# Eight gather rounds placed inside the last attention of a four-layer kernel

## The chip, the core and the metric

The kernel runs on one core of a Trainium2 chip, as one program. Its time is the device time of one execution in microseconds, lower is better. The engines are TensorE (PE in the rows, PEld for its weight loads), VectorE (DVE), ScalarE (ACT), GpSimd (POOL) and SyncE (SP), which here only issues transfers.

## What is computed

Sixteen sequences of 128 tokens, 128 features, pass four layers, each with an attention (or a mix) and a feed-forward part. The change concerns the end of the fourth layer's attention (16 heads of 8, over the tokens and over a context of 77) and the start of its feed-forward part, which is this:

```python
def _L3_ffn_ref(x, controller, f1, bias, f2):
    B, L, d = x.shape
    t = controller.shape[1]                      # 32 tokens of a group
    grouped = x.reshape(B, L // t, t, d)
    logits = jnp.einsum('bgtd,des->bgtes', grouped, controller)   # 32 experts, 4 sets
    logits = logits + tie
    perm = (logits == jnp.max(logits, axis=-3, keepdims=True)).astype(x.dtype)
    dispatched = jnp.einsum('bgtd,bgtes->bgesd', grouped, perm)
    inner = jax.nn.relu(jnp.einsum('bgesd,desf->bgesf', dispatched, f1) + bias)
    intermediate = jnp.einsum('bgesf,esfd->bgesd', inner, f2)
    out = jnp.einsum('bgesd,bgtes->bgtd', intermediate, perm)
    return out.reshape(B, L, d)

x = x + jnp.tanh(g_xattn[3]) * _L3_xattn_ref(_layernorm(x), ctx_1024, ...)
x = x + jnp.tanh(g_ffn[3]) * _L3_ffn_ref(_layernorm(x), ...)
```

Of every 32 tokens, each of the 128 pairs of expert and set takes the one with the largest logit. `dispatched` is this choice, as a matmul of the normalised tokens with the 0/1 matrix `perm`: the gather.

## The kernel before

Every engine has its own instruction queue, written out by hand in order, and waits on semaphores. Sequences are called batches here, numbered 0 to 15; X keeps them on 128 partitions (tokens). Four batches make a group g of 0 to 3.

**The attention.** `tensor_attn3`, `vector_attn3` and `scalar_attn3` run iterations b from -2 to 16, each of eight chunks j (four heads each, over tokens for j under 4, over the context for j from 4). For each chunk TensorE computes the scores of batch b + 2, whose maxima VectorE takes (L2307), and the scores of batch b shifted by their maxima (L2091), which ScalarE exponentiates (L2400). The shifted scores go to two banks in turn, so those of chunk j wait for the exponentials of chunk j - 2. Plain scores use banks 2 and 3, and end with iteration 13. Between the chunks TensorE does the rest: the sums of batch b and the last of b - 1 (L2076, eight matmuls at a time, four side by side in columns), turns maxima for the next batch (L2119), turns the sums back (L2126), turns the output (L2135) and multiplies it (L2141); VectorE normalises and updates X. In iterations 14 and 15, which have no plain scores, TensorE also runs a matmul of nothing in front of every even chunk, a filler (`keep_busy`, L453, 512 columns in bf16).

**The feed-forward part, run ahead.** For each group: statistics of X on VectorE, reciprocal deviation on GpSimd (`rstd`), norms on VectorE (L2240), norms turned on TensorE (L2018) and copied by ScalarE (L1301), the logits (L2023), the choice in three steps on VectorE (L2249, L2251, L2253), the choice turned (L2030) and copied by ScalarE (L2369), and the gather (L2044), whose four banks VectorE (L2264) and ScalarE (L2374) copy out, two each. `tensor_ahead3`, `vector_ahead3` and `scalar_ahead3` say in which iteration and chunk a step stands. Groups 0 and 1 have their choice turned and copied in iteration 13; group 2 has its norms in iteration 14, its logits at chunk 0 of iteration 15 and its choice turned at chunk 7; group 0 is gathered at chunk 1 of iteration 16. The gathers of groups 1, 2 and 3 stand in `tensor_moe3`, behind the attention, with fillers between them, and so does all of group 3, whose last batch is only updated then.

A gather is 16 matmuls: for each batch j of the group and each 32 tokens r, the norms of those 32 partitions are the weights and the turned choice of the same 32 the columns. Four neighbours in program order have different r, so they lie in different row groups of the array, and each r has its own bank (0 to 3):

```python
for j in range(4):
    for r in range(4):
        p = slice(G3 * r, G3 * r + G3)
        m = pe.matmul(D_BANK[r][:, j::4], XN3[g][p, j, :], PT3[g][p, j, :], start=True, stop=True)
```

`first` (L2589) and `second` (L2601) are the experts' two matmuls, then come `rows` (L2618) and the combination (L2629). The weights f1 (2 MB) are loaded in one transfer when the last shifted scores are done (L2744), since they overlay the operands of the attention.

Of the kernel before, what the change touches and what calls it, by code (L numbers as in the profile page):

```python
# [27 lines left out]
G3 = 32  # L28
# [32 lines left out]
def build(nc, t):  # L61
    ctx = ExitStack()
    with ctx:
# [212 lines left out]
        f1_3 = carve("A", ([0], (ES3, F3)), 128)  # L276
        more_xn3 = carve("A", ([9216], (2, 4, D)), 128)
        more_pt3 = carve("A", ([10240], (4, ES3)), 128)
        XN3 = [xn4[:, 0, :, :], xn4[:, 1, :, :], more_xn3[:, 0, :, :], more_xn3[:, 1, :, :]]
# [9 lines left out]
        PT3 = [pt3[:, 0, :, :], pt3[:, 1, :, :], more_pt3, pt3[:, 0, :, :]]  # L289
# [1719 lines left out]
        def tensor_norms_turned3(pe, g):  # L2009
            if g == 0:  # L2010
                pe.wait_ge(prep3_done, block3(3, V3))
            elif g == 1:
                pe.wait_ge(perm3_done, 1)
            else:
                pe.wait_ge(pt3_done, g)
            pe.wait_ge(g_xn_done, 4 * (g + 17))
            for j in range(4):
                m = pe.transpose(PREP3[:, j * 128:(j + 1) * 128], XN3[g][:, j, :], ident[:, :])  # L2018
            m.then_inc(g_xnT_in_psum, 1)
# [13 lines left out]
        def tensor_gather3(pe, g):  # L2033
            pe.wait_ge(pt3_done, g + 1)
            if g == 0:
                pe.wait_ge(max3_done, 8 * B)
                pe.wait_ge(exp3_done, 8 * B)
            else:
                pe.wait_ge(d3_dve_done, 2 * g)
                pe.wait_ge(d3_act_done, 2 * g)  # L2040
            for j in range(4):
                for r in range(4):
                    p = slice(G3 * r, G3 * r + G3)
                    m = pe.matmul(D_BANK[r][:, j::4], XN3[g][p, j, :], PT3[g][p, j, :], start=True, stop=True)  # L2044
            m.then_inc(d3_in_psum, 1)
# [24 lines left out]
        def tensor_attn3(pe):  # L2070
# [23 lines left out]
            def chunks(b, j):  # L2094
# [8 lines left out]
                if not ahead and j % 2 == 0:  # L2103
                    keep_busy(pe, EXP_RING3[j % 2], 1)
# [131 lines left out]
        def vector_tile_norm3(dve, g, j):  # L2236
            if j == 0:
                dve.wait_ge(g_rstd_done, 21 + g)
                dve.wait_ge(g_xnT_in_psum, 15 + g)
            dve.tensor_scalar(XN3[g][:, j, :], X[:, 4 * g + j, :], g_mv[:, g, j, 0:1], g_rstd[:, g, j:j + 1],  # L2240
# [20 lines left out]
        def vector_gathered3(dve, g):  # L2261
            dve.wait_ge(d3_in_psum, g + 1)
# [3 lines left out]
        def vector_ahead3(dve, b, j):  # L2266
# [18 lines left out]
            if b == 14 and 1 <= j < 5:  # L2285
                vector_tile_norm3(dve, 2, j - 1)
            if b == 15 and 1 <= j < 4:
                vector_choose3(dve, 2, j - 1)
            if (b, j) == (15, 5):
                dve.wait_ge(x_updated, 6 * B + 14)  # L2290
                vector_tile_stats3(dve, 3, 0)
                vector_tile_stats3(dve, 3, 1)
            if (b, j) == (16, 1):
# [4 lines left out]
                vector_gathered3(dve, 0)  # L2298
# [67 lines left out]
        def scalar_choice3(act, g):  # L2366
            act.wait_ge(pt3_in_psum, g + 1)
            at_least(act, d3_in_psum, g - 2)
            act.activation(PT3[g].rearrange("p j e -> p (j e)"), PREP3[:, :], ACT.Copy).then_inc(pt3_done, 1)  # L2369

        def scalar_gathered3(act, g):
            act.wait_ge(d3_in_psum, g + 1)
# [3 lines left out]
        def scalar_ahead3(act, b, j):  # L2376
# [8 lines left out]
            if (b, j) == (14, 7):  # L2385
                scalar_g_xnT(act, 18, PREP3)
            if (b, j) == (15, 7):
                scalar_choice3(act, 2)
            if (b, j) == (16, 2):
                scalar_gathered3(act, 0)  # L2390
# [177 lines left out]
        def tensor_moe3(pe):  # L2568
            tensor_gather3(pe, 1)
            keep_busy(pe, bank[6], 4)  # L2570
            tensor_gather3(pe, 2)
            keep_busy(pe, bank[6], 2)
# [5 lines left out]
            tensor_gather3(pe, 3)  # L2578
            keep_busy(pe, bank[6], 2)
            pe.wait_ge(f1_loaded, 16)  # L2580
            pe.wait_ge(d3_act_done, 8)
            pe.wait_ge(d3_dve_done, 8)
            def first(r):

                for e in range(8 * r, 8 * r + 8):
                    for s_ in range(SETS3):
                        es = 8 * (SETS3 * r + s_) + e % 8
                        out = IN_BANK[r][F3 * s_:F3 * s_ + F3, (e % 8) * NG3:(e % 8 + 1) * NG3].rearrange("p (i n) -> p i n", i=4)
                        m = pe.matmul(out, f1_3[:, es, :], d3[:, :, es, :], start=True, stop=True)  # L2589
# [46 lines left out]
        def vector_moe3(dve):  # L2636
# [9 lines left out]
            vector_gathered3(dve, 3)  # L2646
# [56 lines left out]
        def _(sp):  # L2703
# [231 lines left out]
```

## Time and profile before

| | us |
|---|---|
| median of 3 runs | 683.34 |
| lowest and highest | 681.69, 683.96 |
| profiled execution | 683.96 |
| its span in the trace | 682.1 |
| iteration 14 of the attention in the trace | 609.0 to 618.5 |
| iteration 15, to the choice of group 2 turned | 618.5 to 628.0 |
| last output of the attention done | 634.3 |
| first matmul of the experts | 647.15 |

Times inside the program are counted from the span's start. A row of a timeline is one or several like instructions in a row on one engine. The chain of waits is the path that ended last, followed back from the end: each of its pieces starts when the one before has released it.

### The profile page before, as it was taken

The page shows a single profiled execution, that of the slowest core. Times are in us where ns is not written, and L with a number is a line of the kernel's source. Part 1 is how long each engine was busy: PE and PEld are TensorE (multiplying, and loading weights), DVE is VectorE, ACT ScalarE, POOL GpSimd, SP SyncE. Part 2 cuts the span into 40 slices and gives each one's busy share as a digit, 9 for nine tenths or more (in the row PEclk, how much of TensorE's full clock was granted, in tenths as well). Part 3 has the DMA queues.
Part 4 walks back from the last instruction along what each step waited for, and adds up shares of the span by engine and source line. Part 5 has one row for each costly group of instructions (what it writes and reads, how often), then busy time and mean ns, then how long its engine had stood idle before and what let it go on. Part 6 is the DMA issues. An engine that isn't in the chain of part 4 may idle for free.

```text
span 682.1 us, 14840 instructions
## 1 busy us (share of the span) xinstructions
PE 600.1 (88%) x5760; PEld 395.5 (58%) x5761; DVE 433.2 (63%) x1240; ACT 317.1 (46%) x706; POOL 212.4 (31%) x412
## 2 busy tenths in 40 slices
PE   5999999999998899736689799989999889999688
PEld 4666676666756498422556265553556556666474
DVE  3467687877877222779978766626656667762543
ACT  2536354463533343555533212311666667666344
POOL 2123434345364356420011612522235162120000
PEclk9899999999999799767799779989999999999999
DMA  9880000000000352100001051203103021001101
GB/s 288 198 273 1 1 1 1 1 9 9 1 9 19 110 154 77 50 0 0 1 1 37 1 127 53 56 1 101 30 5 106 6 79 34 6 5 61 68 4 62
DMA packets 34183, 34.94 MB, mean 51 GB/s; under 512 B 8794, under 2 KB 29826, under 8 KB 33666
## 3 DMA queue, kind: packets, MB, share of 16 engines
q1 hardware_dynamic: 31648, 31.41, 16.0%
q0 software_dynamic: 1024, 2.11, 0.9%
q8 instruction: 46, 0.75, 0.5%
q10 hardware_dynamic: 1442, 0.48, 0.3%
q14 instruction: 23, 0.19, 0.1%
HBM read 20.02 MB, written 5.26 MB: 37 GB/s over the span
## 4 chain that ended last, share of the span: by engine, by line
PE 61%; DVE 18%; issue 7%; POOL 6%; ACT 4%; DMA 3%; ACTq 0%; POOLq 0%; DVEq 0%; SPq 0%
PE bank L1722 5%; PE bank L600 5%; PE bank L2076 4%; PE bank L524 4%; PE bank L556 4%; PE bank L533 4%; PE bank L2091 3%; PE bank L453 3%; PE bank L1781 3%; POOL y_tokens L1240 2%; PE bank L543 2%; PE bank L568 2%; PE bank L2126 2%; PE bank L2618 2%; PE bank L2135 1%
## 5 line engine op out<-in xcount | busy, mean ns | idle before, releaser
L2307 DVE TENSOR_REDUCE mx<-bank 128x4 f32<-128x512 f32 (+1 forms) x128 | 73.3, 581 | 42.8 <-PE bank L2084 41.3
L2400 ACT ACTIVATE area_a<-bank 128x512 f32<-128x512 f32 (+1 forms) x128 | 74.2, 596 | 46.2 <-PE bank L2091 45.0
L955 ACT ACTIVATE area_a<-bank,beta 128x154 f32<-128x154 f32 x128 | 41.9, 412 | 75.0 <-PE bank L524 75.0
L453 PE MATMUL bank<-ones_b 128*128 128x512 bf16 x176 | 54.1, 401 | 3.2 <-DVE X L1881 0.9
L1043 POOL TENSOR_TENSOR area_a<-area_a,rs 128x512 f32<-128x512 f32 (+1 forms) x48 | 40.8, 878 | 49.5 <-DVE rs L759 49.5
L600 PEld LDWEIGHTS bank<-area_a 128*128 128x128 f32 x320 | 39.5, 191 | 18.4 <-ACT area_a L948 9.7
L600 PE MATMUL bank<-area_a 128*128 128x128 f32 x320 | 46.4, 285 | 0.0
L524 PE MATMUL bank<-ctx_flat,area_a 128*128 128x154 f32 x256 | 42.7, 303 | 0.2 <-ACT area_a L955 0.2
L1722 PE MATMUL bank<-area_a 128*128 128x512 f32 x80 | 42.6, 662 | 0.0
L524 PEld LDWEIGHTS bank<-ctx_flat,area_a 128*128 128x128 f32 x256 | 37.7, 196 | 7.9 <-issue 7.3
L556 PE MATMUL bank<-area_a,xnT 128*128 128x512 f32 (+1 forms) x96 | 41.6, 515 | 0.0
L1280 POOL TENSOR_TENSOR g_veps<-g_mv,eps 128x4 f32<-128x4 f32 x17 | 3.4, 200 | 114.8 <-DVE g_mv L1275 78.4
L765 DVE COPY area_a<-bank 128x512 f32<-128x512 f32 (+1 forms) x32 | 17.8, 556 | 26.4 <-PE bank L543 21.0
L533 PE MATMUL bank<-area_a,ctx_flat 128*64 128x512 f32 x128 | 34.3, 617 | 0.0
L2482 POOL CAST mcol<-mx 128x16 bf16<-128x16 f32 x32 | 5.4, 201 | 84.8 <-DVE mx L2307 84.8
L928 ACT ACTIVATE area_a<-area_a 128x512 f32<-128x512 f32 (+1 forms) x48 | 28.1, 587 | 6.6 <-DVE area_a L747 6.6
L1027 POOL TENSOR_TENSOR ln_veps<-ln_mv,eps 128x1 f32<-128x1 f32 x32 | 6.4, 199 | 77.2 <-DVE ln_mv L723 77.1
L1890 ACT ACTIVATE area_a<-bank 128x512 f32<-128x512 f32 x20 | 11.9, 597 | 39.4 <-PE bank L1722 39.4
L948 ACT ACTIVATE area_a<-bank 128x512 f32<-128x512 f32 (+1 forms) x48 | 26.3, 551 | 8.0 <-PE bank L568 7.9
L453 PEld LDWEIGHTS bank<-ones_b 128*128 128x128 bf16 x176 | 15.5, 102 | 22.9 <-issue 10.4
L568 PEld LDWEIGHTS bank<-ident,area_a 128*128 128x128 f32 x160 | 18.8, 142 | 15.1 <-issue 15.1
L568 PE MATMUL bank<-ident,area_a 128*128 128x128 f32 x160 | 25.7, 278 | 1.7 <-ACT area_a L948 1.7
(368 smaller groups left out, 1452.2 us busy)
## 6 DMA issues: line engine op xcount, KB each, us to landing
area_a<-xn_area SPq DMA_DIRECT2D x48, 128.0 KB, 2.5
area_b<-in_w SPq DMA_DIRECT2D x16, 256.0 KB, 4.7
f<-in_f SPq DMA_DIRECT2D x1, 2048.0 KB
area_a<-in_f SPq DMA_DIRECT2D x1, 2048.0 KB, 8.5
area_b<-xn_area SPq DMA_DIRECT2D x6, 308.0 KB, 5.5
area_a<-in_rows SPq DMA_DIRECT2D x10, 128.0 KB, 2.8
x_slots<-xn_area SPq DMA_DIRECT2D x1, 1032.0 KB, 7.3
area_a<-x_slots SPq DMA_DIRECT2D x8, 129.0 KB, 2.2
```

What stands on the lines that cost most here:

```text
L453: pe.matmul(psum[:, 0:n], ones_b[:, :], ones_b[:, :].unsqueeze(1).to_broadcast([128, n // 128, 128]), start=True, stop=True)
L524: m = pe.matmul(dst[:, (h - lo) * 2 * T:(h - lo + 1) * 2 * T], G0[:, h, :], ctx_flat[:, 2 * g * T:(2 * g + 2) * T], start=True, stop=True)
L533: m = pe.matmul(dst[64 * r:64 * r + 64, :], ctx_flat[:, b * T:b * T + 64], wvo0[:, 8 * n + r:8 * n + 8:2, :], start=True, stop=True)
L556: pe.matmul(S0[c][:, 0:n * w], xnT[:, b % 2, :], kk0[:, b // 2 % 2, lo:hi, (b % 2) * T + t0:(b % 2) * T + t1], start=False, stop=True).the ...
L568: m = pe.transpose(T0[c % 2][:, i * 128:(i + 1) * 128], flat(part), ident[:, :])
L600: m = pe.matmul(WO, eT0[:, i, :], vv0[:, b % 2, i, :], start=(i == 0), stop=(i == 9))
L928: act.activation(probs0(b, c), probs0(b, c), ACT.Exp, scale=DK0 ** -0.5).then_inc(exp_done, 1)
L955: m = act.activation(kk0[:, g % 2, h, :], src[:, (h - lo) * 2 * T:(h - lo + 1) * 2 * T], ACT.Identity, bias=beta0[:, h:h + 1])
L1043: pool.tensor_tensor(e, e, rs0[:, b % 2, lo:hi].unsqueeze(2).to_broadcast([128, hi - lo, SLOTS0[c][1] - SLOTS0[c][0]]), ALU.mult).then_inc ...
L1722: m = pe.matmul(SETS2[n % 2][a][:, :], w13_2[:, a, PAIRS2[n % 5], :], xnT2[:, n // 5, :], start=True, stop=True)
L2307: dve.tensor_reduce(mx3[:, b % 2, aux, heads3(half, 1 - odd)], SCORES_RING3[j % 2][:, 0:4 * n].rearrange("p (h k) -> p h k", k=n), AX.X, A ...
L2400: act.activation((ea3 if aux else em3)[:, heads3(half, odd), :], EXP_RING3[j % 2][0:T if aux else 128, :].rearrange("p (h q) -> p h q", q= ...
```

## The change

Of group 0 all four r, and of group 1 likewise, are no longer gathered as a whole but in rounds of one r each: four matmuls (j of 0 to 3) whose operands lie in the same 32 partitions, into bank 2 or 3 in turn. Six rounds follow chunks 0 to 5 of iteration 14, two follow chunks 0 and 1 of iteration 15. VectorE copies each round out, at the chunk after it. A round waits for the copy of the round before the last. The fillers of iterations 14 and 15 are gone. The steps of group 2 stand later: norms at chunk 6 of iteration 14, norms turned at chunk 2 of iteration 15, logits at chunk 4, choice at chunk 5. Its gather, whole, takes the place of group 0's. Behind the attention, gathers 1 and 2 are gone and ten fillers stand there. Norms and turned choices have two places each again instead of three or four, so those of groups 2 and 3 wait for the rounds that read the place before. f1 is loaded in two parts, experts' columns 0 to 47 into the room that came free.

```diff
-        def tensor_gather3(pe, g):
+        def tensor_gather3(pe, g, rounds, first_bank):
+            for j in range(4):
+                for r in rounds:
+                    p = slice(G3 * r, G3 * r + G3)
+                    m = pe.matmul(D_BANK[first_bank + r - rounds[0]][:, j::4], xn4[p, g % 2, j, :], pt3[p, g % 2, j, :],
+                                  start=True, stop=True)
+            m.then_inc(d3_in_psum, 1)
+
+        def tensor_gather_round3(pe, g, r):
+            if r == 0:
+                pe.wait_ge(pt3_done, g + 1)
+                if g == 0:
+                    pe.wait_ge(max3_done, 8 * B)
+            at_least(pe, d3_dve_done, 4 * g + r - 1)
+            tensor_gather3(pe, g, (r,), 2 + r % 2)
+
+        def tensor_gather_whole3(pe, g):
             pe.wait_ge(pt3_done, g + 1)
+            pe.wait_ge(d3_dve_done, 8 + 2 * (g - 2))
+            at_least(pe, d3_act_done, 2 * (g - 2))
+            tensor_gather3(pe, g, (0, 1, 2, 3), 0)
...
-            if (b, j) == (14, 5):
+            if b == 14 and j < 6:
+                tensor_gather_round3(pe, j // 4, j % 4)
+            if b == 15 and j < 2:
+                tensor_gather_round3(pe, 1, 2 + j)
+            if (b, j) == (15, 2):
                 tensor_norms_turned3(pe, 2)
-            if (b, j) == (15, 0):
+            if (b, j) == (15, 4):
                 tensor_expert_logits3(pe, 2)
...
             if (b, j) == (16, 1):
-                tensor_gather3(pe, 0)
+                tensor_gather_whole3(pe, 2)
...
-                if not ahead and j % 2 == 0:
-                    keep_busy(pe, EXP_RING3[j % 2], 1)
...
+        def vector_gathered_round3(dve, g, r):
+            dve.wait_ge(d3_in_psum, 4 * g + r + 1)
+            dve.tensor_copy(d3_view(g, r), D_BANK[2 + r % 2][:, :].rearrange("p (e j) -> p e j", j=4)).then_inc(d3_dve_done, 1)
...
-            if b == 14 and 1 <= j < 5:
-                vector_tile_norm3(dve, 2, j - 1)
-            if b == 15 and 1 <= j < 4:
-                vector_choose3(dve, 2, j - 1)
+            if b == 14 and 1 <= j < 7:
+                vector_gathered_round3(dve, (j - 1) // 4, (j - 1) % 4)
+            if (b, j) == (14, 6):
+                for u in range(4):
+                    vector_tile_norm3(dve, 2, u)
+            if b == 15 and 1 <= j < 3:
+                vector_gathered_round3(dve, 1, j + 1)
             if (b, j) == (15, 5):
+                for step in range(3):
+                    vector_choose3(dve, 2, step)
...
-            tensor_gather3(pe, 1)
-            keep_busy(pe, bank[6], 4)
-            tensor_gather3(pe, 2)
-            keep_busy(pe, bank[6], 2)
+            keep_busy(pe, bank[6], 10)
...
-            vector_gathered3(dve, 1)
             for j in range(4):
                 vector_tile_norm3(dve, 3, j)
-            vector_gathered3(dve, 2)
...
-            scalar_gathered3(act, 1)
-            scalar_gathered3(act, 2)
...
+                sp.wait_ge(sT3_in_psum, 8 * 12)
+                sp.dma_start(f1_early, t["f1_3"][:, 0:F1_EARLY, :]).then_inc(f1_loaded, 16)
                 sp.wait_ge(sT3_in_psum, 8 * B)
-                sp.dma_start(f1_3, t["f1_3"]).then_inc(f1_loaded, 16)
+                sp.dma_start(f1_late, t["f1_3"][:, F1_EARLY:ES3, :]).then_inc(f1_loaded, 16)
```

TensorE's queue in iteration 14 before, from chunk 0. L453 is a filler, L2091 a chunk's shifted scores, L2018 the norms of group 2 turned.

```order
1609 L453 MATMUL bank<-ones_b 128x512
1610 L2091 MATMUL bank<-area_a 128x128 x4
1611 L2076 MATMUL bank<-area_a,area_b 32x128 x8
1612 L2091 MATMUL bank<-area_a 128x128 x4
1613 L453 MATMUL bank<-ones_b 128x512
1614 L2091 MATMUL bank<-area_a 128x128 x4
1615 L2119 MATMUL bank<-ident_b,mcol 128x128
1616 L2091 MATMUL bank<-area_a 128x128 x4
1617 L2126 MATMUL bank<-ident,area_a 128x128 x8
1618 L453 MATMUL bank<-ones_b 128x512
1619 L2091 MATMUL bank<-area_a,area_b 77x128 x8
1620 L2018 MATMUL bank<-ident,area_a 128x128 x4
```

The same place in the changed kernel, whose lines are numbered a little higher: L2098 is the shifted scores, L2032 a round of the gather, L2131 the sums turned back.

```order
1609 L2098 MATMUL bank<-area_a 128x128 x4
1610 L2083 MATMUL bank<-area_a,area_b 32x128 x8
1611 L2032 MATMUL bank<-area_a,xn 128x128 x4
1612 L2098 MATMUL bank<-area_a 128x128 x4
1613 L2032 MATMUL bank<-area_a,xn 128x128 x4
1614 L2098 MATMUL bank<-area_a 128x128 x4
1615 L2124 MATMUL bank<-ident_b,mcol 128x128
1616 L2032 MATMUL bank<-area_a,xn 128x128 x4
1617 L2098 MATMUL bank<-area_a 128x128 x4
1618 L2131 MATMUL bank<-ident,area_a 128x128 x8
1619 L2032 MATMUL bank<-area_a,xn 128x128 x4
1620 L2098 MATMUL bank<-area_a,area_b 77x128 x4
```

A round stands behind each chunk, where a filler stood in front of every second one, and the norms of group 2 have left the iteration.

TensorE's queue behind the attention before, from the last output (L2141) on. L2044 is a whole gather.

```order
1651 L2141 MATMUL bank<-wo,oT 128x128
1652 L2044 MATMUL bank<-area_a,xn 128x128 x16
1653 L453 MATMUL bank<-ones_b 128x512 x4
1654 L2044 MATMUL bank<-area_a 128x128 x16
1655 L453 MATMUL bank<-ones_b 128x512 x2
1656 L2018 MATMUL bank<-ident,area_a 128x128 x4
1657 L2023 MATMUL bank<-xnT,ctrl 128x512
```

And in the changed kernel, where L2146 is the last output, L451 a filler, L1294 the norms turned and L2018 the logits.

```order
1653 L2146 MATMUL bank<-wo,oT 128x128
1654 L451 MATMUL bank<-ones_b 128x512 x10
1655 L1294 MATMUL bank<-ident,xn 128x128 x4
1656 L2018 MATMUL bank<-xnT,ctrl 128x512
1657 L451 MATMUL bank<-ones_b 128x512 x5
1658 L2025 MATMUL bank<-ident,xn_area 128x128 x4
```

Both gathers left this place; the norms of group 3 are now the first thing that TensorE waits for there.

## Rows read from the trace of the kernel before

**Rows 1.** The page: the chain that ended last, by engine.

```profile
PE 61%; DVE 18%; issue 7%; POOL 6%; ACT 4%; DMA 3%; ACTq 0%; POOLq 0%; DVEq 0%; SPq 0%
```

**Rows 2.** Busy time by stage: from and to, length, then each engine (instructions).

```profile
core 0: us, PE busy (x) PEld busy (x) DVE busy (x) ACT busy (x) POOL busy (x), PEclk, DMA share, GB/s
609.00:618.49 9.49, 8.66 (x123) 5.69 (x120) 2.11 (x9) 6.24 (x13) 0.84 (x4) 1.00 0.03 6
618.49:627.96 9.47, 8.67 (x106) 5.32 (x103) 3.32 (x9) 5.31 (x11) 0.00 (x0) 1.00 0.01 2
...
639.05:647.15 8.10, 4.79 (x46) 2.40 (x47) 3.68 (x6) 2.29 (x5) 0.00 (x0) 1.00 0.01 3
```

**Rows 3.** Chain, iteration 14 (start, duration, what); then TensorE's timeline [wait before].

```profile
609.07 0.32 PE bank L453
609.39 0.33 PE bank L2091 x4
609.72 0.57 PE bank L2076 x16
...
611.27 0.16 PE bank L2119
...
611.79 1.11 PE bank L2126 x8
...
614.11 0.14 issue
...
615.43 0.64 PE bank L2135 x4
...
617.57 0.42 PE bank L2141 x2
...
614.25 0.63 PE L2018 MATMUL bank<-ident,area_a 128*128 128x128 f32 x4 [0.79 <-DVE area_a L2240]
```

**Rows 4.** Chain and TensorE's lines: pieces of four matmuls' worth of f32 columns.

```profile
150.85 0.89 PE bank L600 x8
...
152.97 1.09 PE bank L600 x8
...
619.78 1.06 PE bank L2023 x2
...
634.29 1.15 PE bank L2044 x32
...
644.48 1.22 PE bank L2044 x32
...
L2044 PEld LDWEIGHTS bank<-area_a x64: 181/187/187, 636.8 to 645.3; 32*128 32x128 f32 x64
```

**Rows 5.** Timeline of VectorE: two copies of a gather, one step of a choice.

```profile
635.46 1.29 DVE L2264 COPY area_a<-bank 128x512 f32<-128x512 f32 x2 [0.24 <-PE bank L2044]
...
641.67 0.69 DVE L2251 TENSOR_REDUCE gmax<-tmp 128x16 f32<-128x512 f32 x1
```

**Rows 6.** Timelines behind the attention, of ScalarE, GpSimd, VectorE and TensorE.

```profile
628.43 0.60 ACT L2369 ACTIVATE area_a<-bank 128x512 f32<-128x512 f32 x1 [0.84 <-PE bank L2030]
...
639.05 0.60 ACT L1301 ACTIVATE xnT<-bank 128x512 f32<-128x512 f32 x1
...
635.58 1.01 POOL L1281 TENSOR_TENSOR g_rstd<-g_veps,minus_half 128x4 f32<-128x4 f32 x1
...
636.66 1.11 DVE L2240 TENSOR_SCALAR area_a<-X,g_mv,g_rstd 128x128 f32<-128x128 f32 x4
...
638.40 0.60 PE L2018 MATMUL bank<-ident,area_a 128*128 128x128 f32 x4
```

**Rows 7.** The page, DMA issues: the load of f1, KB, us to landing.

```profile
area_a<-in_f SPq DMA_DIRECT2D x1, 2048.0 KB, 8.5
```

**Rows 8.** TensorE in one microsecond (busy, granted clock); its timeline [wait before].

```profile
663.00:664.00 1.00, 1.00 (x7) 0.50 0.08 16
...
662.63 1.94 PE L2618 MATMUL bank<-ident,area_b 128*128 128x128 f32 x8 [1.49 <-DVE area_b L2655]
```

More of the change, by code:

```diff
@@ L275, in build @@
         D3_PLACE = (2, 3, 0, 1)
[L276 to L279, printed above, removed]
+        F1_EARLY = 48
+        f1_early = carve("A", ([9216], (F1_EARLY, F3)), 128)
+        f1_late = carve("A", ([0], (ES3 - F1_EARLY, F3)), 128)
         in3 = carve("A", ([4096], (E3, NG3)), 128)
@@ L288, in build @@
         pt3 = carve("A", ([19048], (2, 4, ES3)), 128)
-        PT3 = [pt3[:, 0, :, :], pt3[:, 1, :, :], more_pt3, pt3[:, 0, :, :]]
         rows3 = carve("A", ([6144], (2, 4, D)), 128)
@@ L2015, in tensor_norms_turned3 @@
                 pe.wait_ge(pt3_done, g)
[L2016 to L2019, printed above, removed]
+            tensor_g_xnT(pe, g + 16, PREP3)
         def tensor_expert_logits3(pe, g):
@@ L2031, in tensor_choice_turned3 @@
             m.then_inc(pt3_in_psum, 1)
-        def tensor_gather3(pe, g):
-            pe.wait_ge(pt3_done, g + 1)
[L2035 to L2045, printed above, removed]
+        def tensor_gather3(pe, g, rounds, first_bank):
[13 more added lines that the diff above has]
+        def tensor_gather_whole3(pe, g):
+            pe.wait_ge(pt3_done, g + 1)
+            pe.wait_ge(d3_dve_done, 8 + 2 * (g - 2))
+            at_least(pe, d3_act_done, 2 * (g - 2))
+            tensor_gather3(pe, g, (0, 1, 2, 3), 0)
         def tensor_ahead3(pe, b, j):
@@ L2238, in vector_tile_norm3 @@
                 dve.wait_ge(g_rstd_done, 21 + g)
+                at_least(dve, d3_in_psum, 4 * (g - 1) if g >= 2 else 0)
                 dve.wait_ge(g_xnT_in_psum, 15 + g)
-            dve.tensor_scalar(XN3[g][:, j, :], X[:, 4 * g + j, :], g_mv[:, g, j, 0:1], g_rstd[:, g, j:j + 1],
+            dve.tensor_scalar(xn4[:, g % 2, j, :], X[:, 4 * g + j, :], g_mv[:, g, j, 0:1], g_rstd[:, g, j:j + 1],
                               ALU.subtract, ALU.mult).then_inc(g_xn_done, 1)
@@ L2297, in vector_ahead3 @@
                     vector_tile_moments3(dve, 3, u)
-                vector_gathered3(dve, 0)
+                vector_gathered_whole3(dve, 2)
         def vector_attn3(dve):
@@ L2367, in scalar_choice3 @@
             act.wait_ge(pt3_in_psum, g + 1)
-            at_least(act, d3_in_psum, g - 2)
-            act.activation(PT3[g].rearrange("p j e -> p (j e)"), PREP3[:, :], ACT.Copy).then_inc(pt3_done, 1)
+            at_least(act, d3_in_psum, 4 * (g - 1) if g >= 2 else 0)
+            act.activation(pt3[:, g % 2, :, :].rearrange("p j e -> p (j e)"), PREP3[:, :], ACT.Copy).then_inc(pt3_done, 1)
         def scalar_gathered3(act, g):
-            act.wait_ge(d3_in_psum, g + 1)
+            act.wait_ge(d3_in_psum, g + 7)
             for r in (0, 1):
@@ L2384, in scalar_ahead3 @@
                 scalar_choice3(act, 1)
-            if (b, j) == (14, 7):
+            if (b, j) == (15, 3):
                 scalar_g_xnT(act, 18, PREP3)
@@ L2389, in scalar_ahead3 @@
             if (b, j) == (16, 2):
-                scalar_gathered3(act, 0)
+                scalar_gathered3(act, 2)
         def scalar_attn3(act):
@@ L2577, in tensor_moe3, with f1 @@
             keep_busy(pe, bank[6], 1)
-            tensor_gather3(pe, 3)
+            tensor_gather_whole3(pe, 3)
             keep_busy(pe, bank[6], 2)
-            pe.wait_ge(f1_loaded, 16)
-            pe.wait_ge(d3_act_done, 8)
-            pe.wait_ge(d3_dve_done, 8)
+            pe.wait_ge(f1_loaded, 2 * 16)
+            pe.wait_ge(d3_act_done, 4)
+            pe.wait_ge(d3_dve_done, 12)
+            def f1(es):
+                return f1_early[:, es, :] if es < F1_EARLY else f1_late[:, es - F1_EARLY, :]
             def first(r):
@@ L2588, in first @@
                         out = IN_BANK[r][F3 * s_:F3 * s_ + F3, (e % 8) * NG3:(e % 8 + 1) * NG3].rearrange("p (i n) -> p i n", i=4)
-                        m = pe.matmul(out, f1_3[:, es, :], d3[:, :, es, :], start=True, stop=True)
+                        m = pe.matmul(out, f1(es), d3[:, :, es, :], start=True, stop=True)
                 m.then_inc(in3_in_psum, 1)
```

6 lines of the change are left out of this document (3 added, 3 removed).

## The prediction

> **What bounds the kernel now.** I read the page first, for the engine on which the chain of waits spends most: TensorE, 61% of the span [rows 1]. The change touches only the end of the program, so I cut that end into stages [rows 2]. Iterations 14 and 15 of the last attention take 9.49 and 9.47 us, and TensorE is busy for 8.66 and 8.67 us of them. ScalarE, which exponentiates each chunk, is busy for 6.24 and 5.31 us and VectorE for 2.11 and 3.32. So in these two iterations TensorE sets the pace; in both together it idles 1.6 us. The chain in order of time says the same: its pieces in iteration 14 are TensorE's, one after another [rows 3]. Behind the attention it is different. From 634.29 to 647.15 every engine has gaps: this is a sequence of short steps (gather, copy, normalise, transpose, logits, choice, gather) in which each waits for the one before.
>
> **What a round costs.** Today a whole gather is 16 f32 matmuls of 32 rows, dealt out over the four row groups of the array, and takes 1.15 us [rows 4]. So one group takes four matmuls in that time, beside three others. A round of the changed kernel is exactly one such group: four matmuls whose operands lie in the same 32 partitions, with nothing beside them. What must be streamed is four times 128 f32 columns. The same amount appears three times in the trace: four full-height f32 matmuls take 0.89 us behind another full-height one and 1.09 us behind a piece of another shape, and one f32 matmul of 512 columns takes 1.06 us [rows 4]. Every round stands between pieces of another shape, so I take 1.06 us. The bounds are 0.89, and 1.22 for the longest whole gather seen, since one lane can hardly last longer than four. Eight rounds are 8.5 us (7.1 to 9.8) in place of two whole gathers of 1.15 and 1.21 us behind the attention. I use "lane" for a row group.
>
> **Iteration 14.** Six rounds enter it, behind chunks 0 to 5. I add up TensorE's row as it then stands, in the durations of today: eight chunks of shifted scores at 0.33 are 2.6 us; four half sums at 0.57 are 2.3; the maxima turned 0.16; the sums turned back 1.11; output turned 0.64, output 0.42 [rows 3]; six rounds 6.36. Sum 13.6 us. Gone are the four fillers, the transposes of group 2's norms (0.63 us) and 0.79 us in which TensorE waited for those norms [rows 3]. Against 9.49 us that is +4.1. I look for covers: ScalarE needs 6.2 us in this iteration and VectorE 2.1 plus six copies of 0.65 plus four norms, some 7.2 us, both far under 13.6, so neither is late, and neither hides anything: the rounds are simply on the path. The new wait for a bank (a round may start when the copy of the round before the last is out) costs nothing: rounds come at least 1.06 + 0.33 us apart and a copy takes 0.65 us [rows 5]. On VectorE the copy of round 3 is queued behind the normalisation of batch 13, which waits for the sums turned back; TensorE issues those before that round, so it is not held up.
>
> **Iteration 15.** Up to the choice turned (627.96 today, 9.47 us from 618.49): eight chunks 2.5 (two of them back to back), three half sums 1.7, two rounds 2.1, norms turned 0.6, sums turned back 1.1, logits 1.06, output turned and output 1.06. Sum 10.1 us, +0.7. Here the fillers go, and most of the 0.8 us in which TensorE was idle [rows 2], since the logits no longer stand in front of chunk 1 and of what ScalarE does with it. The logits move from chunk 0 to chunk 4 and the choice on VectorE to chunk 5: three steps of 0.7 us each [rows 5], 2.2 us with hops, while TensorE has chunks 5 to 7, the output and the sums before it asks for the result, some 3.1 us. So the later choice costs nothing, with 0.9 us to spare. The whole gather of group 2 stands where that of group 0 stood; its operand comes from ScalarE at 629.03, before TensorE is through with its sums [rows 6]. Cost nothing.
>
> **Behind the attention.** Gathers 1 and 2, their four copies each and six fillers leave; ten fillers come, at most 0.32 us each as the longest of today [rows 3], so done by 637.5. In the chain the two gathers with their copies are 4.8 us, from 634.29 [rows 4] to ScalarE's next step at 639.05 [rows 6]. But another sequence runs beside them and is late next: the last update of X, its statistics, GpSimd's rstd (ends 636.59), four norms on VectorE (636.66 to 637.77). Only then can they be turned. Today the transposes start at 638.40; VectorE to TensorE takes 0.14 us at the same step of group 2 [rows 3], so they can start at 637.91, 0.5 us earlier. ScalarE is then free at once, where today its copies end as the transposes do. Everything behind (logits, choice, gather 3, experts, combine) keeps its sequence. So of 4.8 us only 0.5 come back; I allow 0.3 to 0.7.
>
> **The weights' load.** f1 comes in 0.75 and 1.25 MB instead of 2 MB at 627.0. SyncE's queue is in order, and the first piece stands behind the last row of maxima, so it starts in iteration 14 whatever its own semaphore says, and behind the transfer that iteration 15 needs. The second is issued with the last shifted chunk, now some 4.8 us later, near 632. Even at the 8.5 us of the whole load [rows 7] it lands at 640.3, and the experts start near 651. Cost nothing.
>
> **Sum.** +4.1 + 0.7 - 0.5 = +4.3 us. Against the profiled execution (683.96 us, span 682.1) that is 688.3; this execution lies 0.6 us over the median of the runs, 683.34, from which it would be 687.6. I say 688.0. With rounds of 0.89 us it is +4.8 - 1.4 - 0.7 = +2.7, 686.4; with 1.22 it is +4.8 + 1.3 - 0.3 = +5.8, 689.8. Over 0.3% (2.05 us) is what a measurement of this kernel can tell from no change; I use it as the bound below.
>
> **Rivals.**
> First, *the rounds hide in the array* (no change). A round's rows are its own, so it may run beside neighbours in other rows, as the four lanes of a whole gather do. If a round cost only a quarter of a gather and an entry, 0.4 us, the eight would be 3.2 us and not 8.5, and the sum -1.0: 683.0. For it: the whole gather and the sums of 32 columns show such concurrency. Against: the neighbours are of another shape, and each piece of the chain starts where the last ends. It decides in favour of "slower by more than can be told" once a round is above 0.8 us.
>
> Second, *ScalarE paces the iterations* (faster). Then TensorE's additions would lie in its waits and all 4.8 us behind the attention might return: 679.2. It decides from the idle time: TensorE would need some 6 us of it in the two iterations, and the rows show 1.6 [rows 2]; and the norms' sequence would have to be earlier too.
>
> Third, *the weights of one row group load in series* (much slower). Within a whole gather the loads of one group run under the matmuls of another. In a round there is no other group. A load record of this line lasts 187 ns [rows 4]; if each of eight passes in a round had to wait for one, a round would be 1.06 + 8 x 0.187 = 2.6 us and the time about 12 us more, 700. Against it: eight full-height passes, whose loads share every row group, take 0.89 us, 0.11 us each, with load records as long, so a load there runs under the pass before. The Trainium skill, "TensorE: Matmul & The Clock Gate", section Part 3: Packing small matmuls, says that a weight load overlaps a matmul in flight only when the row group differs; an estimate by its figure for a load of 128 columns (columns divided by 1.2, 107 ns) would put 0.85 us on each round and give 695. Those full-height rows speak against it.
>
> Fourth, *the clock*. TensorE's granted clock is 1.00 to the end of the experts' matmuls and falls to 0.50 (1.2 GHz) after a wait of 1.49 us for VectorE [rows 8]; the eight transposes there take 1.94 us, where eight elsewhere take 1.11 [rows 3]. With what follows at that level the dip costs some 1.5 us. The changed kernel has a gap before the turned norms of group 3, where now gathers run. A new dip there would double transposes and logits, some +2 us: 690.3. The present one may also fall away, -1.5. That this moves is likely to be chance.
>
> **Chances.** The forecast (rounds serial, on the path) 0.72; the same with a new dip 0.08; serial loads 0.05; rounds hidden 0.11; ScalarE's pace 0.04. Faster 0.04, same 0.11, slower 0.85. The range takes in the forecast with both ends of a round and a dip lost at the low end or gained at the high: 685.4 to 691.5, about 8 in 10.
>
> **What would show it.** In the changed trace: iteration 14 near 13.6 us with TensorE busy throughout and its four-matmul pieces 0.9 to 1.2 us each; iteration 15 near 10.1; ScalarE waiting longer for shifted scores; from the last output to the experts' first matmul 12.4 us instead of 12.9; norms, not copies, as what the transposes wait for. Wrong would be: pieces of 0.4 us or less, a choice turned that waits for VectorE, a granted clock under 1 before the experts, or TensorE waiting for a copy.

## The result, and the profile after

| | before | after |
|---|---|---|
| median of 4 runs, us | 682.83 | 703.58 |
| lowest and highest | 681.69, 683.96 | 702.69, 704.55 |
| profiled execution, its span | 683.96, 682.1 | 703.78, 702.0 |

The ratio is 1.030, with a 95% interval of 1.0277 to 1.0322: about 20 us slower, where the prediction said some 4. The page of the changed kernel, first the clock that TensorE was granted in 40 slices of the span, then the chain by engine, which answers to [rows 1].

```profile
PEclk9899999999999799869699899999999999956999
...
PE 65%; DVE 14%; issue 7%; POOL 6%; ACT 5%; DMA 3%; ACTq 0%; POOLq 0%; DVEq 0%; SPq 0%
```

The slices are 17.6 us wide. The one with a 5 and its neighbour with a 6 cover 614 to 649 us, the iterations that the change touches. The stages of the changed kernel, as [rows 2] has them for before: up to iteration 14, iteration 14, iteration 15, from there to the experts' first matmul, the rest.

```profile
core 0: us, PE busy (x) PEld busy (x) DVE busy (x) ACT busy (x) POOL busy (x), PEclk, DMA share, GB/s
609.00:612.07 3.07, 3.07 (x64) 2.15 (x64) 1.68 (x6) 2.47 (x6) 2.02 (x7) 1.00 0.03 5
612.07:634.79 22.72, 22.72 (x160) 17.91 (x161) 6.38 (x15) 6.29 (x12) 0.65 (x4) 0.55 0.12 38
634.79:649.27 14.48, 14.48 (x119) 10.63 (x119) 4.71 (x11) 5.79 (x11) 0.00 (x0) 0.65 0.01 1
649.27:668.61 19.34, 13.50 (x144) 8.02 (x142) 8.21 (x23) 5.33 (x10) 1.21 (x2) 0.92 0.20 69
668.61:702.00 33.39, 27.10 (x704) 20.53 (x704) 13.34 (x28) 16.32 (x28) 0.00 (x0) 1.00 0.09 34
```

In iterations 14 and 15 TensorE is busy without a gap (22.72 of 22.72 us, 14.48 of 14.48), and the third last column, the granted clock, says 0.55 and 0.65: most of that work ran at 1.2 GHz. Against before, whose iteration 14 begins at 609.07 and is 9.42 us long, iteration 15 is 9.47, the next stage 19.19 (627.96 to 647.15) and the rest 34.95 (to 682.10): iteration 14 begins 3.0 us later, behind work that the change leaves alone, and the four stages give +13.3, +5.0, +0.15 and -1.6. Together 19.9, the difference of the two spans. The -1.6 is the dip of [rows 8], which is missing here (clock 1.00 in the last row). For the 3.0 no cause is shown: up to iteration 14 the clock is at half for 61.5 us in both executions, in different places. The two iterations are 18.3 us.

Where the clock changed, in quarters of a microsecond, TensorE alone:

```profile
614.00:614.25 0.25, 0.25 (x5) 1.00 0.00 0
614.25:614.50 0.25, 0.25 (x4) 0.60 0.00 0
614.50:614.75 0.25, 0.25 (x2) 0.50 0.00 0
```

And the chain of the changed kernel, to be read against [rows 3]. L2032 is a round (x8: four f32 matmuls in two passes each) and, as x32, a whole gather; L2098 are the shifted scores, L2131 the sums turned back, L2140 the output turned, L2018 the logits, L451 a filler, L1294 the norms of group 3 turned.

```profile
612.97 1.08 PE bank L2032 x8
614.05 0.33 PE bank L2098 x4
614.38 2.00 PE bank L2032 x8
616.38 0.54 PE bank L2098 x4
...
619.68 1.90 PE bank L2131 x8
...
645.31 1.05 PE bank L2018 x2
...
655.60 2.16 PE bank L451 x10
657.76 1.39 issue
659.15 0.64 PE bank L1294 x4
...
665.23 1.92 PE bank L2032 x32
```

The first round begins at 612.97 and takes 1.08 us. The clock falls between 614.25 and 614.50, as the second begins, and TensorE had not waited for anything in between. The second round and all after it take 2.00 us, the shifted scores 0.54 to 0.57 instead of 0.33, the sums turned back 1.90 instead of 1.11. The last round ends at 640.87, and only 4.1 us after it the clock is back: the logits at 645.31 take 1.05 us, as in [rows 4] (1.06). Between the sixth round and the seventh lie 7.6 us of other work, and in them it didn't come back:

```profile
628.73:636.34 7.61, 7.61 (x83) 0.50 0.01 2
```

All eight executions of the changed kernel lie between 701.54 and 704.55 us, with a mean clock of 0.932 to 0.939.

### The profile page after: what moved, and what is told of

It reads as the page before. It is cut to its first block, busy times and chain, and to the rows that moved or that the text cites. A ratio compares the mean times of both kernels' runs of the same rounds, so it can differ in the third digit from the quotient of the medians.

```text
span 702.0 us, 14835 instructions
## 1 busy us (share of the span) xinstructions
PE 618.8 (88%) x5757; PEld 412.6 (59%) x5757; DVE 438.4 (62%) x1244; ACT 315.6 (45%) x702; POOL 212.8 (30%) x412
## 3 DMA queue, kind: packets, MB, share of 16 engines
q1 hardware_dynamic: 31792, 31.41, 15.6%
## 4 chain that ended last, share of the span: by engine, by line
PE 65%; DVE 14%; issue 7%; POOL 6%; ACT 5%; DMA 3%; ACTq 0%; POOLq 0%; DVEq 0%; SPq 0%
PE bank L598 5%; PE bank L1720 5%; PE bank L2083 4%; PE bank L522 4%; PE bank L554 4%; PE bank L531 4%; PE bank L2098 4%; PE bank L451 4%; PE bank L1779 3%; PE bank L2032 3%; POOL y_tokens L1238 2%; PE bank L541 2%; PE bank L566 2%; PE bank L2131 2%; PE bank L1294 2%
## 5 line engine op out<-in xcount | busy, mean ns | idle before, releaser
L451 PE MATMUL bank<-ones_b 128*128 128x512 bf16 x172 | 53.7, 414 | 1.7 <-DVE X L1879 0.9
L1720 PE MATMUL bank<-area_a 128*128 128x512 f32 x80 | 40.7, 637 | 0.0
L451 PEld LDWEIGHTS bank<-ones_b 128*128 128x128 bf16 x172 | 15.7, 104 | 21.8 <-issue 11.2
L2098 PE MATMUL bank<-area_a,area_b 64*77 64x128 bf16 x256 | 25.1, 229 | 3.2 <-ACT area_a L2415 2.9
L2098 PE MATMUL bank<-area_a 64*128 64x128 bf16 x256 | 25.9, 227 | 2.3 <-DVE mx L2322 2.3
```

The lines of the kernel that those rows point to most:

```text
L451: pe.matmul(psum[:, 0:n], ones_b[:, :], ones_b[:, :].unsqueeze(1).to_broadcast([128, n // 128, 128]), start=True, stop=True)
L1720: m = pe.matmul(SETS2[n % 2][a][:, :], w13_2[:, a, PAIRS2[n % 5], :], xnT2[:, n // 5, :], start=True, stop=True)
L2098: return pe.matmul(EXP_RING3[j % 2][0:n, i * 128:(i + 1) * 128], keys3(b, aux, p, ROWS3, c), queries3(b, p, ROWS3, c), start=True, stop=True)
```

## The experiments

Two theories stood first. A: the missing fillers let the clock fall. B: matmuls that use one row group of 32 (a quarter of the array's height) let it fall. "Narrow" is below a matmul with operands on 32 partitions that has no neighbour in another row group. Some kernels below have two groups of executions, 6 to 20 us apart, of which the profiled one shows one; the kernel before, timed beside them, never left 678.89 to 688.22 us in 58 executions. Where a kernel was run once, its clock is the evidence and its time is not.

**The fillers back in the changed kernel.**

```diff
+                if not ahead and j % 2 == 0:
+                    keep_busy(pe, EXP_RING3[j % 2], 1)
```

> The changed kernel with the eight fillers of iterations 14 and 15 put back, one in front of each even chunk; all rounds stay. In the changed kernel the granted clock falls to 0.50 just behind the first round (614.4 us) and stays there to 645. Theory A, the missing fillers alone let the clock fall: here it stays 1.00 through both iterations, a round takes 1.06 us, iteration 14 takes 13.6 + 1.2 = 14.8 us and 15 some 11.3, and the time is 683 + 5.3 + 1.9 - 0.5 = about 690. Theory B, matmuls of one row group let it fall, whatever fillers stand between: the clock falls to 0.50 all the same and the time is 703 or more. Theory C, it takes both: as A.

Measured 707.47 us (706.19 to 709.10), ratio 1.0336 (1.0282 to 1.0389). Two windows of it, columns as before with TensorE alone, and the first round in its timeline:

```profile
614.00:614.50 0.50, 0.50 (x6) 0.75 0.00 0
615.00:620.00 5.00, 5.00 (x26) 0.50 0.00 0
```

```profile
611.90 1.15 PE L2032 MATMUL bank<-area_a,xn 32*128 32x128 f32 x8
```

Again it falls, 2.3 us after the first round begins, and no execution is under 706 us. A is false: the missing fillers alone don't explain the fall.

**The kernel before without its fillers.** The same two lines taken out of it.

> The kernel before with only the eight fillers of iterations 14 and 15 taken out; gathers stay whole, behind the attention. Theory A (missing fillers alone): the clock falls to 0.50 in iteration 14 or 15 and these two take 17 us of work at half the clock, some 25 to 30 us instead of 19, so 690 to 695. Theory B (row groups) and theory C (both needed): the clock stays 1.00 and the two iterations lose the fillers' 1 to 2 us, so 681 to 683.

Measured 687.06 us (684.09 to 690.19), ratio 1.0056 (1.0021 to 1.0092).

```profile
609.72:618.67 8.95, 7.51 (x117) 5.32 (x117) 2.04 (x9) 6.30 (x13) 0.77 (x4) 1.00 0.03 6
618.67:627.21 8.54, 7.10 (x98) 4.69 (x99) 3.32 (x9) 5.23 (x11) 0.00 (x0) 1.00 0.01 2
633.00:636.00 3.00, 2.95 (x36) 2.20 (x37) 1.39 (x4) 0.56 (x2) 1.21 (x2) 0.62 0.03 11
```

Iterations 14 and 15 keep 1.00 and are together 1.4 us shorter, though TensorE idles 1.4 us in each. In this profile the clock dips behind them (the third row), and over ten executions the kernel is 0.56% slower by the ratio. So it doesn't pay to leave the fillers out; that this dip is what costs the time is not shown beyond the one profile. Their absence is not what happened in iteration 14.

**The rounds on the full height of the array.** A gather of groups 0 and 1 then isn't the reference's.

```diff
-                    p = slice(G3 * r, G3 * r + G3)
+                    p = slice(G3 * r, G3 * r + G3) if len(rounds) > 1 else slice(0, 128)
```

> The changed kernel, without fillers, whose eight rounds read all 128 partitions instead of 32: as many matmuls and columns, same order and waits, but the full height of the array. What the gather of groups 0 and 1 holds is then not the reference's. Theory A (missing fillers alone): the clock falls as in the changed kernel, 703. Theories B and C (the one row group takes part): the clock stays 1.00, a round takes 1.06 us, iteration 14 takes 13.6 us, the time is the 688 of the prediction.

```profile
610.59:624.00 13.41, 13.41 (x160) 1.00 0.20 64
624.00:633.98 9.98, 9.98 (x119) 1.00 0.01 2
```

Same instructions, same places, same columns streamed, and the clock is 1.00 in both iterations, which take 13.41 and 9.98 us, where the prediction had 13.6 and 10.1. B it is, or at least the 32-row shape. That execution took 692.43 us. The kernel was timed again later:

> The rounds of the change on all 128 rows of the array (slices 0 to 127 in place of 32 partitions; the gathers of groups 0 and 1 are then not the reference's), now in many executions. If a matmul on 32 rows alone lets the clock fall: every execution near 685 to 692 us, that is the forecast's 688 with the dips of the tail, none near 700. If the fall hangs on something else that the first look missed by chance (the missing fillers, the later steps of group 2): some or most executions at 698 to 706.

Ten executions lie between 685.99 and 695.35, median 691.36, ratio 1.0086 (1.0043 to 1.0129): +5.9 us by the ratio, beside the +4.3 of the prediction's sum, which lies inside the interval. None came near 700.

**The rounds on 64 rows** (the same line with `slice(64 * (r // 2), 64 * (r // 2) + 64)`).

> The changed kernel, without fillers, with each round's four matmuls on 64 partitions instead of 32 (the gathered values of groups 0 and 1 are then not the reference's). Same columns, same order, so at full clock the same 13.4 us for iteration 14. Theory B (how few rows work at a time decides): between the two, so either 1.00 like the full height and like the pairs, which also have 64 rows at work, or a fall later than in the changed kernel. If the pairs held the clock only by their fillers, it falls here.

688.80 us in one execution, and the clock held:

```profile
608.00:630.00 22.00, 21.98 (x295) 1.00 0.17 44
```

> The rounds of the change on 64 rows (two row groups each; the gathers of groups 0 and 1 are then not the reference's), now in many executions. If 64 rows at work are enough as such: all executions at 684 to 690. If 64 rows lie at an edge, as the pairs of row groups without fillers did (which were between 682 and 704): two sets of executions, one below 690 and one near 695 to 704. I expect the second.

Ten executions between 684.63 and 694.09, median 689.50, ratio 1.0081 (1.0044 to 1.0118). I expected two groups; there is one.

**Two row groups side by side in the changed kernel, with the fillers.** Rounds r and r + 1 in one go, into banks 2 and 3.

```diff
-            tensor_gather3(pe, g, (r,), 2 + r % 2)
+            tensor_gather3(pe, g, (r, r + 1), 2)
...
-            if b == 14 and j < 6:
-                tensor_gather_round3(pe, j // 4, j % 4)
+            if b == 14 and j in (0, 2, 4):
+                tensor_gather_pair3(pe, j // 4, j % 4)
```

> The changed kernel with fillers back and the eight rounds drawn together to four pairs, two row groups side by side in banks 2 and 3, behind chunks 0, 2 and 4 of iteration 14 and chunk 0 of iteration 15. If the row groups run beside each other a pair takes about 1.1 us like a round, so the four save 4.2 us against the kernel with fillers back. Theories A and C: clock 1.00, 685 to 687. Theory B: clock falls here too, or less deep, 695 to 700.

Measured 685.51 us (683.13 to 690.18), ratio 1.0029 (0.9991 to 1.0067), the clock at 1.00 in both iterations.

```profile
612.13:634.53 22.40, 22.15 (x285) 1.00 0.13 39
```

```profile
613.35 1.11 PE bank L2032 x16
...
614.49 1.30 DVE area_a L2271 x2
...
615.83 1.16 PE bank L2032 x16
```

A pair takes what one round takes, so half of the rounds' time is gone, but the second pair waits 1.3 us for the copies of the first. The pairs moved apart, without fillers:

> The changed kernel with its eight rounds drawn together to four pairs of row groups (banks 2 and 3), behind chunks 0, 3 and 7 of iteration 14 and chunk 1 of 15, without fillers. Theory B: clock 1.00 through both; a pair takes 1.09 us, iteration 14 about 11.0 and 15 about 8.9 us, so 1.0 us more than before, 0.5 us back behind the attention: no change that can be told, 683 to 685. If the fillers were what held the clock beside the pairs in the earlier run: it falls, 695 or more.

Eleven executions, median 685.40 us, mean 689.3, in two groups: seven between 682.30 and 685.97, four at 692.41, 696.80, 698.84 and 704.17. The ratio, 1.0 (0.9964 to 1.0037), leaves out the three longest. The profiled one is of the second group (L2033 is a pair):

```profile
608.08 1.09 PE bank L2033 x16
...
612.64 2.01 PE bank L2033 x16
```

```profile
610.00:610.50 0.50, 0.31 (x4) 0.87 0.00 0
```

Here TensorE had waited some 0.5 us for ScalarE just before the clock fell. So two row groups in a piece are no safe case without fillers. With them the profiled execution held, and as it was the longest of the ten (690.18 us), the others most likely did too.

**One narrow round only**, the other seven on the full height (that gather isn't the reference's).

```diff
+                    p = slice(G3 * r, G3 * r + G3) if len(rounds) > 1 or (g, r) == (0, 0) else slice(0, 128)
```

> The changed kernel, without fillers, with only its first round (group 0, rows 0 to 31) on 32 partitions; the other seven read all 128, so what they gather is not the reference's. Theory B1, a round in one row group is a trigger: the clock falls to 0.50 near the second round as in the changed kernel. Theory B2, it takes several of them: it stays 1.00 through both iterations, as with eight full-height rounds (13.4 and 10.0 us). I expect B2, since the two whole gathers of 32 rows in a row behind the attention of the kernel before left the clock at 1.00.

```profile
609.50:609.75 0.25, 0.25 (x5) 1.00 0.00 0
609.75:610.00 0.25, 0.25 (x2) 0.59 0.00 0
...
613.00:614.00 1.00, 1.00 (x10) 0.90 0.00 0
614.00:642.00 28.00, 25.24 (x312) 1.00 0.24 78
```

One execution, of 695.62 us. The round begins at 608.28. One is enough, and with no narrow round behind it the clock is back at about 613.2. I had expected that it takes several. The full-height round that the fall caught took 1.88 us, so height no longer helps once the clock is down.

**Each round only its first matmul** (the gathers of groups 0 and 1 lack the other three batches: `for j in range(4 if len(rounds) > 1 else 1)`).

> The changed kernel with each of the eight rounds cut to its first matmul (a quarter of groups 0 and 1 is gathered): same order, waits and copies. It gives the price of the other 24 matmuls. My sum: each is 0.21 us on TensorE's path, so 5.1 us less than at full clock with whole rounds: iteration 14 from 13.4 to 9.6 us, iteration 15 from 10.0 to 8.7. If ScalarE or VectorE had covered a part of the rounds, less would go. A round then costs 0.42 us. Theory B: the clock stays 1.00; time 683 to 685.

I missed again. One execution, of 691.70 us, and after two rounds of 0.41 us, at 608.53 and 609.27, the clock falls:

```profile
609.00:610.00 1.00, 1.00 (x11) 1.00 0.06 16
610.00:611.00 1.00, 1.00 (x6) 0.51 0.00 0
611.00:630.00 19.00, 19.00 (x136) 0.50 0.13 44
```

**Narrow rounds far from the change.** In the kernel before, three rounds of four matmuls behind chunks 1 to 3 of iteration 9, on 32 rows and on 128; their results go unused.

```diff
+            if b == 9 and j in (1, 2, 3):
+                pe.wait_ge(prep3_done, block3(3, V3))
+                for i in range(4):
+                    pe.matmul(PREP3[:, i * 128:(i + 1) * 128], wv3[0:32, 0, :], wo3[0:32, :], start=True, stop=True)
```

> The kernel before with three rounds of four unused matmuls of 32 rows (weights as operands, bank 5), behind chunks 1, 2 and 3 of iteration 9, where plain and shifted scores run side by side. At full clock they cost 3 x 1.06 = 3.2 us. Theory B: the clock falls to 0.50 near the second of them and comes back some 3 us after the last, which costs another 4 to 6 us. If it needs an iteration without plain scores it stays 1.00.

> As the run before, but the extra matmuls read 128 partitions. The clock stays 1.00 and the three cost 3.2 us less what iteration 9 had idle.

One execution of each. With 32 rows, the windows and the first extra round in the chain (L2051):

```profile
567.00:570.00 3.00, 3.00 (x41) 1.00 0.00 1
570.00:571.00 1.00, 1.00 (x12) 0.53 0.00 0
571.00:580.00 9.00, 9.00 (x80) 0.50 0.03 6
580.00:581.00 1.00, 1.00 (x22) 0.85 0.00 0
```

```profile
567.49 1.08 PE bank L2051 x8
```

With 128 rows, in the same place:

```profile
540.00:598.00 58.00, 51.52 (x906) 1.00 0.13 35
```

The two kernels differ in the partitions of the operands alone. The fall needs neither group 2's later steps nor the early load of f1 nor the end of the attention: it goes with the shape. The clock came back at 580.2, 5.6 us after the last extra round ended (574.59), where I had expected some 3.

**The whole gathers of before, group by group.** Their two loops swapped, so that four neighbours in program order share a row group.

> The kernel before with the two loops of a gather exchanged, nothing else: the same 16 matmuls, but the four of one row group follow each other, so nothing runs beside them. Each gather then lasts 16 x 0.213 + 0.2 = 3.6 us instead of 1.15. All four are on the path (with fillers around them): +2.4 us each, +9.8 us, 692, if the clock stays 1.00. Theory B: one row group at a time makes the clock fall here too, in a place with fillers, and the time is some 5 to 12 us more, 697 to 704. Theory A would leave it at 692.

698.21 us (692.90 to 699.01), ratio 1.0181 (1.0102 to 1.0260).

```profile
631.47 2.76 PE bank L2044 x32
...
637.97 2.75 PE bank L2044 x32
640.71 1.82 PE bank L453 x4
642.53 5.06 PE bank L2044 x32
```

```profile
640.50:641.00 0.50, 0.50 (x3) 0.67 0.00 0
```

The first two, at full clock, take 2.76 us, less than four rounds (4.3) and less than I expected, more than twice the 1.15 us of [rows 4]; an overlap of neighbouring groups where they meet would explain that, but no run tests it. The clock falls at the end of the second. The order of a loop alone cost 1.8% (1.0 to 2.6), in longer gathers and at half clock.

**More work around the narrow rounds.** Two kernels, each made from the changed one. The first has three unused matmuls in the row group r ^ 2 in turn with the four of each round (and waits for their operands). The second has three fillers in front of every round.

> The changed kernel, without fillers, with three unused matmuls added to each round: same shape, operands in the row group two further on (the other half of the array), written to bank 5, in turn with the round's own. The rounds' work and order stay; only now another row group works beside them. So far the clock fell to 0.50 within some 1.5 us in every kernel with rounds in a single group of 32 rows (the change, fillers back, one round of 32, rounds of one matmul), and in none where 64 or 128 rows worked together (full height, rounds of 64, pairs). Theory B (nothing works beside the round's 32 rows): the clock stays 1.00 in both iterations, which take 13.4 and 10.0 us, and the time is about 688, 15 less than the change. Theory D (the 32-row shape itself lets it fall, beside whatever): it falls, 703 or more.

Four executions: 686.10, 699.72, 700.31 and 705.50; in the profiled one (700.31) the clock falls within 611 to 612.

```profile
611.00:612.00 1.00, 1.00 (x13) 0.72 0.00 0
```

The first round began at 609.01. So B, taken as one row group alone, is too narrow: going by the times, three executions of four fell with a second group at work beside it.

> The change with three fillers (full height, 512 bf16 columns each, some 0.22 us) in front of every round of 32 rows, 24 of them. They add 0.65 us to each round of iterations 14 and 15, 5.3 us in all. If the share of narrow rounds in TensorE's work decides: the clock stays at 1.00 in both iterations and the time is 688 + 5.3 = 693 us. If the presence of such rounds decides: it falls to 0.50 in iteration 14 as in the change, and the time is 704 + 2 x 5.3, some 714 us. One filler in front of every second chunk didn't help; I expect the second at 0.6.

Four executions: 692.97, 693.66, 702.29, 702.40, ratio 1.0164 (1.0086 to 1.0241). The two low ones are what I had worked out for a clock that holds (693). The profiled one is high:

```profile
619.00:620.00 1.00, 1.00 (x11) 1.00 0.91 381
620.00:621.00 1.00, 1.00 (x6) 0.52 0.14 55
```

Here five rounds, from 609.05 on, ran at full clock, and it fell 11 us after the first had begun. So the rounds' presence doesn't decide alone. Three fillers each put the fall off in this execution and, going by the times, kept it away in two of four. They cost more than they save: even the low ones are 9 us above before.

## Why the prediction was wrong, point by point

*What bounds the kernel.* Right. TensorE set the pace of both iterations, more than before, and everything added there went onto the path.

*A round costs 1.06 us* (0.89 to 1.22). Right at full clock: 1.08 in the changed kernel; 1.09, 0.95 and 0.89 on the full height, the shortest behind another full-height piece. On the row of before I chose the right neighbour. The Trainium skill, "TensorE: Matmul & The Clock Gate", section Why this matters for your kernels, says that a single matmul on 32 rows takes as long as one on 128 and that only side by side do they gain; the trace agrees, with 1.08 us beside 1.09.

*Iterations 14 and 15 take 13.6 and 10.1 us.* Right as a sum of work: 13.41 and 9.98 with the same instructions at 1.00. In the changed kernel they took 22.7 and 14.5.

*The clock* is the step of the prediction that failed. The fourth rival looked for it only in the gap before group 3's norms, priced it at +2 us and gave it 0.08. The removed fillers were costed as time alone, and nothing asked what the added matmuls do to the clock while TensorE is busy. In fact it fell inside iteration 14, with TensorE at work for all of 614.25 to 614.50, and stayed down for some 31 us. Against the 23.4 us that both iterations take at 1.00, the changed kernel's 37.2 are 13.8 us more. The sum had 686.4 us for the span and it was 702.0, so the miss is 15.6: the 13.8, less 0.3 by which the sum for the two iterations was too high, the 3.0 ahead of iteration 14 and 0.7 for a dip at the last gather, less the 1.6 of the dip that is missing. "A granted clock under 1 before the experts" stands in the prediction as a sign of being wrong, and that is the sign that came. The row that could have warned was not in the trace of before: it had no narrow piece without neighbours, and ahead of each of the ten falls that half-microsecond windows show in it up to TensorE's last matmul, TensorE had idled for 1.2 to 2.6 of the last 4 us. In the changed kernel it had not idled at all from 610 to 614.25. What could be done was to treat a shape that the trace does not show as unpriced for the clock too, and to widen the upper end by a half clock over both iterations.

*The rivals.* Rounds hidden in the array: no, each is a piece of its own in the chain. ScalarE as the pace: no, it is busy for 6.29 of the 22.72 us. Weights loaded in series, +12 us: the total came nearer to its 700 than to any other number of mine, for another reason; rounds of 1.08 us exclude it. The Trainium skill, "TensorE: Matmul & The Clock Gate", section Part 3: Packing small matmuls, has the rule that a load overlaps only a matmul of another row group. By that rule the rounds would have been longer; the measured 1.08 us speak against it. What brought the time near it is a rival that I did not have.

*Behind the attention.* Right in what is late next. The chain calls the 1.39 us before 659.15 "issue", but VectorE's four norms end at 659.04, 0.11 us before the transposes start:

```profile
657.93 1.11 DVE L2246 TENSOR_SCALAR xn<-X,g_mv,g_rstd 128x128 f32<-128x128 f32 x4 [1.40 <-POOL g_rstd L1279]
```

The transposes start 3.55 us behind the end of the last output, where before it was 4.11 (634.29 to 638.40), so 0.56 us came back of the 0.5 forecast. The stage to the experts is yet not shorter (13.0 us from 655.60 to 668.61, 12.9 before, 12.4 forecast), as a dip of the clock caught the last gather: 1.92 us at 665.23, 1.22 in [rows 4]. The later choice, the new waits for banks and the load of f1 cost nothing, as said.

*What stays open.* Row groups at work explain the cases at the ends: rounds on 32 rows were followed by the fall in every profile, rounds on the full height in none. This rests on eight executions of the changed kernel and four with one filler in front of each even chunk, none under 701 us, against ten on the full height, none near 700; the kernels with one narrow round, with rounds of one matmul and with extra rounds in iteration 9 ran once each. They don't explain why the same kernel holds in one execution and not in the next (pairs without fillers, partners, three fillers), nor why rounds on 64 rows held in both profiles and came near 700 in none of eleven executions, while two groups of 32 did. Nor do they explain why the clock stays down through 7.6 us without rounds and comes back at other times after 4. Which quantity the chip goes by was not measured. That the high executions that have no profile are those with the fall is read from their times and their mean clock (0.922 to 0.939 in the pairs' high group, 0.950 to 0.965 in the low one) and not from a window.

No version was faster than the kernel before. The pairs with fillers are equal to it within their interval; without fillers they are so only in the executions that keep the clock.

## What to carry to other kernels

Small matmuls on 32 rows belong side by side in different row groups, in the innermost loop: a quarter of the gather cost as much as the whole (1.08 us beside 1.15), and alone it took TensorE's clock with it, here for 31 us. Two row groups side by side were no safe case either, without fillers. When work is spread out to fill gaps, look whether the pieces keep the company that made them cheap, and read the granted clock of the stretch before the durations. And price a half clock over the whole stretch whenever a change brings a shape of matmul that the trace of before doesn't have.

## What the runs showed that was not expected

- TensorE's granted clock fell from 1.00 (2.4 GHz) to 0.50 (1.2 GHz) without any idle time: 0.25 of 0.25 us busy in the quarter in which it fell. The Trainium skill, "TensorE: Matmul & The Clock Gate", section HAM oscillation — how this bites in real kernels, puts such falls down to gaps in which TensorE idles. Here the trace differs and shows one without a gap, and the kernel before without fillers idles 1.4 us in each of iterations 14 and 15 and keeps 1.00.
- One narrow round of 1.08 us, or two of 0.41, was enough. In the profiles the fall came 1.3 to 2.6 us after the start of the first round (11 us with three fillers in front of each). The clock came back 4.1 us after the last round ended in the changed kernel (640.87 to 645.0), 5.6 us in iteration 9, and 3.4 us after the fall where there was only one round; but it stayed at 0.50 through the 7.6 us between the sixth round and the seventh.
- Which execution loses the clock is not fixed by the code: four of eleven with pairs, three of four with partners, two of four with three fillers, going by their times.
